# Moving VectorE's unit vectors, low halves and divisions across the maxima, and writing the slope tables in spread pieces

## The chip, the cores and the metric

The kernel runs on one core of one Trainium2 chip. The metric is the device time of one execution in microseconds (us), the median of several executions.

## The reference

Token embedding, one attention block with ALiBi slopes, two null keys and unit-length queries and keys, and one mixture-of-experts block, for 2 sequences of 2048 tokens. The change lies in the attention:

```python
q = (xn @ Wq).reshape(b, n, h, dh).transpose(0, 2, 1, 3)      # h = 16, dh = 64, n = 2048
k, v = jnp.split(x @ Wkv, 2, axis=-1)                         # reshaped alike, null keys put in front
q = _l2norm(q) * q_scale
k = _l2norm(k) * k_scale
sim = jnp.einsum('bhid,bhjd->bhij', q, k) * SCALE
bias = -jnp.abs(jcol[None, :] - irow[:, None])
sim = sim + slopes * bias
sim = jnp.where(causal, -neg, sim)
attn = jax.nn.softmax(sim, axis=-1)
out = jnp.einsum('bhij,bhjd->bhid', attn, v)
return out.transpose(0, 2, 1, 3).reshape(b, n, h * dh) @ Wout
```

## The kernel before

The attention runs through 16 pairs of heads, and the work of several pairs overlaps: while pair t is attended (scores, exponentials, sums, values), the maxima of the rows and the projections of the next pairs are computed in between. One plan gives each piece of work a planned time, and each engine issues its pieces in the order of those times; an engine never runs a later piece ahead of one that waits. For each group of two projected tiles (the last, of two rows, stands alone) the chain is: ScalarE squares and copies, VectorE sums the squares, GpSimd takes the inverse root, VectorE scales to unit vectors (`unit`), ScalarE writes their fp16 high half (`high`), VectorE writes the low half (`low`), TensorE transposes both (`turn`), ScalarE copies the result out (`keep`). VectorE also takes the maxima of each score unit (`max`, every 2 planned units, at 0.1 past the grid), divides the outputs (`divide`), and adds half of the probabilities' sums of the second row group. The slope tables that `max` adds are written by ScalarE, and VectorE adds the causal corner to them ahead of the first maxima of a pair.

Of the kernel before, what the change touches and what calls it, by code (L numbers as in the profile page):

```python
# [6 lines left out]
def lm_tower_kernel(nc, x, table, tok_bias, norm_g, norm_b, Wq, Wkv, q_scale, k_scale, null_kv, Wout,  # L7
# [8 lines left out]
    ALU = mybir.AluOpType  # L16
    ACT = mybir.ActivationFunctionType
# [6 lines left out]
    NN = null_kv.shape[1] // 2  # L24
# [3 lines left out]
    T = N // 128  # L28
    G = 4
    GW = G * 128  # L30
    NG = T // G
    NP = H // 2
# [8 lines left out]
    PAIRS = NB * NP  # L41
# [18 lines left out]
    PAIR = 2 * BLKS  # L60
# [8 lines left out]
    for it in range(T):  # L69
        a = it // G  # L70
# [6 lines left out]
    SLOTS = NG + 1  # L77
    last_unit = [max(n for n in range(UNITS) if units[n][0] // G == ig) for ig in range(NG)]
    WR = 512 + NN
# [8 lines left out]
    for n in range(PAIRS * PAIR):  # L88
        hd, ig, jt, _, _ = block_of(n % PAIR)
# [4 lines left out]
    for n in range(PAIRS * PAIR):  # L94
        hd, ig, jt, _, _ = block_of(n % PAIR)
# [6 lines left out]
    def at(time, kind, *which):  # L102
        plan.append((round(time, 4), len(plan), kind, which))
# [6 lines left out]
    def turn_of(time, most=2):  # L110
        if grid and grid[0] <= time < grid[0] + PAIR * PAIRS - 1:

            i = max(math.floor((time - grid[0] - 3.36) / CYCLE), 0)
            def room(i):
                near = sum(abs(other - (grid[0] + CYCLE * i + 3.1)) < 2.0 for other in taken)
                return most - kept_free.get(i, 0) - near

            while filled.get(i, 0) >= room(i) or grid[0] + CYCLE * i + 3 + 0.12 * filled.get(i, 0) < time:
                i += 1
            filled[i] = filled.get(i, 0) + 1  # L120
            return grid[0] + CYCLE * i + 3 + 0.12 * (filled[i] - 1)
        apart = 0.6 if time < 0 else 1.05
        for other in sorted(taken):
            if abs(other - time) < apart - 1e-6:
                time = other + apart
        taken.append(time)
        return time
# [8 lines left out]
    def embed(b, t0, step):  # L136

        lag = (2.6, 0.8) if b == 0 else (3.9, 1.2)
        for e in range(T // 2):
# [11 lines left out]
    halves, shifts = {}, {}  # L151

    LAGS = [dict(square=0.7, ssq=0.9, inv=1.0, unit=2.0, high=2.9, low=3.3, turn=5.55),
            dict(square=1.0, ssq=2.2, inv=3.4, unit=5.2, high=6.0, low=7.2, turn=8.0)]

    last_p = [-1000.0]

# [48 lines left out]
    wout_from, sums_at = [-1000.0], {}  # L206

    def attend(t, t0):
        for k in range(BLKS):
            at(t0 + 2 * k, "scores", t, k)  # L210
        for m in range(PAIR):
            at(t0 + m - 0.9 * (m % 2) + 0.8, "exp", t, m)
            at(t0 + m - 0.9 * (m % 2) + 2.6, "sum_p", t, m)
            at(t0 + CYCLE * (m // CYCLE + 1) + 1, "values", t, m)
        for ig in range(NG):
            k = last_block[ig]
            s0 = t0 + CYCLE * (k // 2 + 1) + (1.3 if k % 2 == 0 else 3.3)
            if k % 2:
                keep_free(PAIR // CYCLE * t + k // 2 + 1)
            sums_at[(t, ig)] = s0  # L220
            at(s0, "sums", t, ig)
            at(s0 + 0.8, "keep_l", t, ig)
            at(s0 + 0.8 + 0.1, "turn_l", t, ig)
            at(s0 + 2.5, "inv_l", t, ig)
            at(s0 + 2.5 + 0.1, "spread_l", t, ig)

            at(s0 + (8.0 if t < PAIRS - 1 else 10.8), "divide", t, ig)

    added = {}

    def write(t):
        for ig in range(NG):
            for k in range(G // 2):

                last = t == PAIRS - 1
                w0 = turn_of(max(sums_at[(t, ig)] + (14.9 if last else 9.1), wout_from[0] + (1.1 if last and ig == NG - 1 else 3.0)))
                wout_from[0] = w0
                at(w0, "wout", t, ig, k)
                at(w0 + 0.6, "add_o", t, ig, k)
                added[(t // NP, G // 2 * ig + k)] = w0 + 0.6  # L240
# [94 lines left out]
    s0 = turn_of(-20)  # L335
# [7 lines left out]
    t0 = max(shifts[(0, ig)] - 2 * blocks.index((ig, 0, 128, 0)) for ig in range(NG))  # L343
    grid.append(t0)
    for t in range(PAIRS):
        attend(t, t0 + PAIR * t)
        at(t0 + PAIR * t - 50.0 if t else -13.75, "tables", t)
        at(t0 + PAIR * t - 38.0 if t else -11.0, "tables_k", t)
    for t in range(PAIRS):
        write(t)  # L350
    for t in range(1, PAIRS):
# [61 lines left out]
    with ctx:  # L413
        def sb(name, shape, dt=fp32):
            return ctx.enter_context(nc.sbuf_tensor(name, shape, dt))

        def sem(name):
            return ctx.enter_context(nc.semaphore(name))
# [3 lines left out]
        mask_a = sb("mask_a", [128, 128 + NN], bf16)  # L422
        pos = sb("pos", [128, WR], fp16)
        tab_l = sb("tab_l", [128, 2, 2, 512], bf16)
        tab_r = sb("tab_r", [128, 2, 2, WR], bf16)
        key0 = sb("key0", [128, T, SLOTS])
        tab_k = sb("tab_k", [128, 2, T, SLOTS])
        tab_g = sb("tab_g", [128, 2, T])
        mask_k = sb("mask_k", [128, 256], bf16)
        mask_q = sb("mask_q", [128, 256], bf16)  # L430
        top_row = sb("top_row", [128, 128], fp16)
        slopes = sb("slopes", [128, H])
        back = sb("back", [128, H])
        key_pos = sb("key_pos", [128, TK])
        btab = sb("btab", [128, H, TK])
        group_pos = sb("group_pos", [128, T])
# [154 lines left out]
        ta_done = sem("ta_done")  # L591
        nk_in = sem("nk_in")
        tab_ready = sem("tab_ready")
        tabk_ready = sem("tabk_ready")
        a_ready = sem("a_ready")
        a_read = sem("a_read")
# [51 lines left out]
        def need(eng, s, n):  # L648
            if n > 0:
                eng.wait_ge(s, n)  # L650
# [325 lines left out]
        def _(act):  # L976
# [72 lines left out]
                need(act, o_read, o)  # L1049
                nc.scalar.activation(rl[:, :], shared_of("sums", t, ig)[:, :], ACT.Copy).then_inc(l_read, 1)  # L1050

            def tables(t):
                if t == 0:
                    act.wait_ge(c_pool, POOL_MASK[0])
                need(act, a_read, 2 * UNITS * (t - 1))
                for hd in range(2):
                    hh = 2 * (t % NP) + hd
                    slope = slopes[:, hh:hh + 1]
                    nc.scalar.activation(tab_l[:, t % 2, hd, :], pos[:, 0:512], ACT.Copy, scale=slope).then_inc(tab_ready, 1)
                    nc.scalar.activation(tab_r[:, t % 2, hd, :], pos[:, :], ACT.Identity, bias=back[:, hh:hh + 1], scale=slope).then_inc(tab_ready, 1)  # L1060

            def tables_k(t):
                if t == 0:
                    act.wait_ge(c_pool, POOL_ALL[0])
                need(act, aug_ready, NG * t)
                for hd in range(2):
                    hh = 2 * (t % NP) + hd
                    slope = slopes[:, hh:hh + 1]
                    nc.scalar.activation(tab_k[:, hd, :, :], key0[:, :, :], ACT.Copy, scale=slope).then_inc(tabk_ready, 1)
                    nc.scalar.activation(tab_g[:, hd, :], group_pos[:, :], ACT.Copy, scale=slope).then_inc(tabk_ready, 1)  # L1070

            def store_y(b, e):
                act.wait_ge(yt_ready, T // 2 * b + e + 1)
# [80 lines left out]
        def _(dve):  # L1154
# [7 lines left out]
            def link(ins):  # L1162
                dve.wait_ge(chain, step(ins))
# [74 lines left out]
            def low_(t, g):  # L1238
# [4 lines left out]
                else:  # L1243
                    nc.vector.tensor_tensor(blk[0:NN, (PG * t + g) % 2, 768:896], tqk[0:NN, (PG * t + g) % 2, 256:384],
                                            blk[0:NN, (PG * t + g) % 2, 256:384], ALU.subtract).then_inc(blk_ready, 1)

            def max_(t, n):
                it, c, k0, w, diag = units[n]
                if n == 0:
                    dve.wait_ge(tab_ready, 4 * (t + 1))  # L1250
                    need(dve, mk_ready, NG * t)
                    for hd in range(2):
                        link(nc.vector.tensor_tensor(tab_r[:, t % 2, hd, WR - 128 - NN:], tab_r[:, t % 2, hd, WR - 128 - NN:], mask_a[:, :], ALU.add))
                for hd in range(2):
                    tab = tab_r[:, t % 2, hd, WR - w:] if diag else tab_l[:, t % 2, hd, 0:w]
                    dve.wait_ge(a_ready, 2 * (UNITS * t + n) + hd + 1)
                    nc.vector.tensor_tensor_reduce(bank(A0 + hd)[:, 0:w], bank(A0 + hd)[:, 0:w], tab, 1.0, NEG, ALU.add, ALU.max,  # L1257
                                                   mx[:, hd, it, c:c + 1]).then_inc(a_read, 1)

            def shift(t, ig):  # L1260
                k = NG * t + ig
                its = slice(G * ig, G * ig + G)
                dve.wait_ge(a_read, 2 * (UNITS * t + last_unit[ig] + 1))
                if ig == 0:
                    dve.wait_ge(tabk_ready, 4 * (t + 1))
                nc.vector.tensor_tensor(mk[:, :, :, :], mx[:, :, its, :], tab_k[:, :, its, :], ALU.add).then_inc(mk_ready, 1)
                dve.wait_ge(mk_ready, k + 1)
                nc.vector.tensor_reduce(rowmax[:, :, :], mk[:, :, :, :], AX.X, ALU.max).then_inc(max_ready, 1)
                dve.wait_ge(max_ready, k + 1)
                need(dve, aug_tr, k - 1)  # L1270
                nc.vector.tensor_tensor(aug[:, k % 2, 0:2 * G].rearrange("p (a u) -> p a u", a=2), tab_g[:, :, its], rowmax[:, :, :], ALU.subtract).then_inc(aug_ready, 1)

            def keep_shift(t, ig):
                k = NG * t + ig
# [181 lines left out]
            for _, _, kind, which in plan:  # L1456
                if kind == "max":
                    max_(*which)
                elif kind == "shift":
                    shift(*which)  # L1460
                elif kind == "keep_shift":
# [363 lines left out]
```

## Time and profile before

| | before |
|---|---|
| time, median of 2 | 2621.15 us (2620.94 to 2621.36) |
| the profiled execution's own time | 2626.01 us |
| its span | 2624.3 us |
| TensorE matmul (PE) busy | 2262.9 us, 86% |
| VectorE (DVE) busy | 1813.6 us, 69% |
| GpSimd (POOL) busy | 1534.3 us, 58% |
| ScalarE (ACT) busy | 1420.0 us, 54% |
| DVE `low` line L1241, PE `turn` line L1573 on the chain that ended last | 3%, 3% |

The profile is one execution; busy times are the sums of the instructions of an engine, and a wait is the idle time of an engine ahead of an instruction, put down to the instruction that released it. The chain that ended last is followed back from the last instruction; its shares are shares of the span. PE holds 65% of it, DVE 16%, GpSimd 5%, ScalarE 3%, and 7% is time with no wait that the profile shows.

### The profile page before, as it was taken

The numbers are of one execution on the slowest core, as the hardware profiler recorded it, in microseconds if no ns is written. First come the engines' busy times: TensorE is split into PE (matmuls) and PEld (weight loads), VectorE is DVE, ScalarE is ACT, GpSimd is POOL, SyncE is SP. The second block draws the span as 40 slices with busy tenths as digits, with TensorE's granted clock in tenths as the row PEclk, the third lists the DMA queues.
The fourth block names the chain that finished last, engine by engine and source line by source line (L and its number), as shares of the span: only waits on it lengthen the run. The fifth ranks groups of instructions, "written<-read, shape, count | busy, mean of one in ns | idle before, by whom it ended". The sixth has DMA issues, their size and how long they took to land.

```text
span 2624.3 us, 51073 instructions
## 1 busy us (share of the span) xinstructions
PE 2262.9 (86%) x16362; PEld 1213.8 (46%) x16362; DVE 1813.6 (69%) x4953; ACT 1420.0 (54%) x3103; POOL 1534.3 (58%) x1621
## 2 busy tenths in 40 slices
PE   3788898989888987779899889898898988988898
PEld 2434444444444443344444444444444444447787
DVE  4667686767677776757777777767676768675555
ACT  3455565656555654546565656555655555444452
POOL 6365665656586655456565657475757566660624
PEclk9889999999999998889999999999999999999999
DMA  2000101010010010000101000000000000213554
GB/s 48 3 17 7 34 16 34 16 26 24 24 35 26 12 26 13 13 23 22 27 22 28 13 16 11 6 17 10 18 9 18 6 16 6 86 62 103 176 170 135
DMA packets 112405, 89.95 MB, mean 34 GB/s; under 512 B 53200, under 2 KB 96336, under 8 KB 112144
## 3 DMA queue, kind: packets, MB, share of 16 engines
q1 hardware_dynamic: 104464, 65.70, 9.3%
q0 software_dynamic: 7680, 20.98, 2.6%
q8 instruction: 137, 2.24, 0.4%
q14 instruction: 124, 1.02, 0.1%
HBM read 52.94 MB, written 33.29 MB: 33 GB/s over the span
## 4 chain that ended last, share of the span: by engine, by line
PE 65%; DVE 16%; issue 7%; POOL 5%; DMA 3%; ACT 3%; SPq 0%; POOLq 0%; DVEq 0%; ACTq 0%
PE ps L1634 16%; PE ps L1614 15%; PE ps L1564 8%; PE ps L1561 5%; DVE ps L1257 4%; PE ps L1587 4%; PE ps L1616 4%; PE ps L1573 3%; PE ps L1656 3%; DVE blk L1241 3%; PE ps L1644 2%; ACT probs L1043 2%; DVE acc L1297 2%; DVE tqk L1235 2%; PE ps L1721 1%
## 5 line engine op out<-in xcount | busy, mean ns | idle before, releaser
L909 POOL TENSOR_TENSOR acc<-acc,probs 128x512 f32<-128x512 f32 (+4 forms) x929 | 911.5, 981 | 316.2 <-ACT probs L1043 223.1
L1043 ACT ACTIVATE probs<-ps,btab 128x512 f32<-128x512 f32 (+4 forms) x1408 | 753.2, 586 | 449.5 <-PE ps L1616 255.2
L1257 DVE CUSTOM_DVE_ANT_0 ps<-ps,tab_l 128x512 f32<-128x512 f32 (+1 forms) x896 | 567.8, 675 | 354.3 <-PE ps L1587 352.3
L1634 PE MATMUL ps<-probs,arena 128*64 128x512 f32 (+4 forms) x2816 | 576.2, 522 | 12.2 <-ACT probs L1043 6.6
L1614 PE MATMUL ps<-arena 64*128 64x512 f16 (+4 forms) x4224 | 502.1, 343 | 35.9 <-ACT probs L1043 34.1
L1257 DVE CUSTOM_DVE_ANT_0 ps<-ps,tab_r 128x258 f32<-128x258 f32 (+2 forms) x512 | 208.3, 448 | 207.7 <-PE ps L1587 205.4
L1614 PEld LDWEIGHTS ps<-arena 64*128 64x128 f16 (+1 forms) x4224 | 145.3, 94 | 438.1 <-ACT probs L1043 199.2
L1634 PEld LDWEIGHTS ps<-probs,arena 128*64 128x64 f32 (+1 forms) x2816 | 171.3, 139 | 275.8 <-issue 235.6
L1564 PE MATMUL ps<-wqkv,xT 128*128 128x256 f32 (+1 forms) x1088 | 288.8, 389 | 0.0
L1587 PE MATMUL ps<-arena 64*128 64x512 f16 (+4 forms) x1408 | 242.8, 340 | 34.3 <-DVE mx L1257 30.7
L887 POOL TENSOR_SCALAR nsq<-ssq 128x8 f32<-128x8 f32 x144 | 48.8, 339 | 348.8 <-DVE ssq L1223 348.2
L1616 PE MATMUL ps<-arena,top_row 64*128 64x512 f16 (+4 forms) x1408 | 242.3, 340 | 0.0
L890 POOL TENSOR_TENSOR rnorm<-nsq,minus_half 128x8 f32<-128x8 f32 x144 | 225.5, 1566 | 12.0
L1297 DVE TENSOR_TENSOR acc<-acc,probs 128x512 f32<-128x512 f32 (+4 forms) x255 | 222.8, 874 | 1.6
L1573 PE MATMUL ps<-ident,blk 128*128 128x128 f16 x1024 | 91.7, 241 | 151.3 <-DVE blk L1241 149.8
L1023 ACT ACTIVATE arena<-ps 128x1024 f16<-128x1024 f16 x128 | 130.8, 1022 | 164.1 <-PE ps L1573 163.5
L1001 ACT ACTIVATE sq<-ps 128x256 f32<-128x256 f32 (+1 forms) x272 | 102.6, 377 | 183.5 <-PE ps L1564 179.3
L1257 DVE DVE_READ_ACCUMULATOR2_ANT mx<- 128x1 f32 x1408 | 197.0, 140 | 0.0
L1564 PEld LDWEIGHTS ps<-wqkv,xT 128*128 128x128 f32 (+1 forms) x1088 | 185.4, 191 | 20.6 <-issue 0.4
L1561 PE MATMUL ps<-wqkv,xnT 128*128 128x128 f32 x1024 | 178.7, 299 | 3.2 <-ACT tqk L1006 2.0
L1561 PEld LDWEIGHTS ps<-wqkv,xnT 128*128 128x128 f32 x1024 | 144.3, 197 | 54.3 <-issue 49.9
L909 POOL TENSOR_TENSOR acc<-probs 128x512 f32<-128x512 f32 x79 | 107.1, 1356 | 104.1 <-ACT probs L1043 99.8
(187 smaller groups left out, 2976.8 us busy)
## 6 DMA issues: line engine op xcount, KB each, us to landing
rl<-l_row SPq DMA_DIRECT2D x128, 128.0 KB, 3.0
x_rows<-arena SPq DMA_DIRECT2D x78, 128.0 KB, 2.6
tqk<-x_rows SPq DMA_DIRECT2D x78, 128.0 KB
y_rows<-arena SPq DMA_DIRECT2D x78, 128.0 KB
wqkv<-in_Wkv SPq DMA_DIRECT2D x32, 128.0 KB, 2.7
arena<-in_w SPq DMA_DIRECT2D x16, 256.0 KB, 4.0
out<-h SPq DMA_DIRECT2D x8, 512.0 KB, 3.4
wqkv<-in_Wq SPq DMA_DIRECT2D x16, 128.0 KB, 2.7
```

The lines of the kernel that those rows point to most:

```text
L890: pool.tensor_tensor(rnorm[0:rows, (PG * t + g) % 2, cs], nsq[0:rows, (PG * t + g) % 2, cs], minus_half[0:rows, cs], ALU.pow).then_inc(rno ...
L909: pool.tensor_tensor(a, probs[0:rows, (n - 2) % PB, 0:GW] if first else a, p, ALU.add).then_inc(sum_pool, 1)
L1043: nc.scalar.activation(probs[0:rows, n % PB, 0:w], bank(S0 + n % 2)[0:rows, 0:w], ACT.Exp, bias=btab[0:rows, hh, z:z + 1]).then_inc(exp_do ...
L1257: nc.vector.tensor_tensor_reduce(bank(A0 + hd)[:, 0:w], bank(A0 + hd)[:, 0:w], tab, 1.0, NEG, ALU.add, ALU.max, mx[:, hd, it, c:c + 1]).th ...
L1297: nc.vector.tensor_tensor(a, probs[0:rows, (n - 2) % PB, 0:GW] if first else a, p, ALU.add).then_inc(sum_dve, 1)
L1561: mm(o[:, 0:128], xnT[:, c, 128 * s:128 * s + 128], wqkv[:, r, c, 0:128], start=(c == 0), stop=(c == C - 1))
L1564: last = mm(o[0:rows, 128:384], xT[:, c, 128 * s:128 * s + rows], wqkv[:, r, c, 128:384], start=(c == 0), stop=(c == C - 1))
L1573: last = tr(dst[:, o:o + 128], blk[:, (PG * t + g) % 2, o:o + 128], ident16[:, :])
L1587: mm(bank(A0 + hd)[:, 0:w], s[HALF[hd], 0, 0, 128 * it:128 * it + 128], s[HALF[hd], 0, 1, k0:k0 + w], start=True, stop=True).then_inc(a_re ...
L1614: mm(bank(S0 + hd)[0:rows, 0:w], s[HALF[hd], kp, 1, j], s[HALF[hd], qp, 0, q], start=(kp == qp), stop=False)
L1616: last = mm(bank(S0 + hd)[0:rows, 0:w], top_row[HALF[hd], 0:rows], augq[r][HALF[hd], q], start=False, stop=not diag)
L1634: mm(bank(O0 + o % 2)[DH * hd:DH * hd + DH, c0:GW], vt[t % 2][0:rows, jt, hd, :], probs[0:rows, n % PB, 0:GW - c0], start=(jt == 0), stop= ...
```

## The change

In the plan for all pairs but the first, the inverse root, `unit`, `high` and `low` get planned times 0.3 to 0.4 units sooner; the transposes keep theirs. With the maxima at every even unit plus 0.1, `unit` and `low` then stand ahead of a maxima pair behind which they stood. `divide` is planned one unit sooner, and the output projection of the last row group 1.9 units later. The slope tables of a pair are written by ScalarE in four pieces, two units apart, instead of four in a row, and about 15 units sooner; the causal corner is added by VectorE in two pieces at times of their own instead of at the start of the first maxima; the small tables `tab_k` and `tab_g` get a second buffer and are written sooner.

```diff
@@ -151,7 +151,7 @@
     halves, shifts = {}, {}
 
     LAGS = [dict(square=0.7, ssq=0.9, inv=1.0, unit=2.0, high=2.9, low=3.3, turn=5.55),
-            dict(square=1.0, ssq=2.2, inv=3.4, unit=5.2, high=6.0, low=7.2, turn=8.0)]
+            dict(square=1.0, ssq=2.2, inv=3.0, unit=4.9, high=5.6, low=6.9, turn=8.0)]
 
     last_p = [-1000.0]
 
@@ -224,7 +224,7 @@
             at(s0 + 2.5, "inv_l", t, ig)
             at(s0 + 2.5 + 0.1, "spread_l", t, ig)
 
-            at(s0 + (8.0 if t < PAIRS - 1 else 10.8), "divide", t, ig)
+            at(s0 + (7.0 if t < PAIRS - 1 else 10.8), "divide", t, ig)
 
     added = {}
 
@@ -233,7 +233,7 @@
             for k in range(G // 2):
 
                 last = t == PAIRS - 1
-                w0 = turn_of(max(sums_at[(t, ig)] + (14.9 if last else 9.1), wout_from[0] + (1.1 if last and ig == NG - 1 else 3.0)))
+                w0 = turn_of(max(sums_at[(t, ig)] + (14.9 if last else 9.1 if ig < NG - 1 else 11.0), wout_from[0] + (1.1 if last and ig == NG - 1 else 3.0)))
                 wout_from[0] = w0
                 at(w0, "wout", t, ig, k)
                 at(w0 + 0.6, "add_o", t, ig, k)
@@ -344,8 +344,11 @@
     grid.append(t0)
     for t in range(PAIRS):
         attend(t, t0 + PAIR * t)
-        at(t0 + PAIR * t - 50.0 if t else -13.75, "tables", t)
-        at(t0 + PAIR * t - 38.0 if t else -11.0, "tables_k", t)
+        for hd in range(2):
+            for right in range(2):
+                at(t0 + PAIR * t - 65.6 + 2 * (2 * hd + right) if t else -13.75, "tables", t, hd, right)
+            at(t0 + PAIR * t - 53.0 + 2.0 * hd if t else -13.0, "mask_table", t, hd)
+            at(t0 + PAIR * t - 56.6 + 2 * hd if t else -11.0, "tables_k", t, hd)
     for t in range(PAIRS):
         write(t)
     for t in range(1, PAIRS):
@@ -424,8 +427,8 @@
         tab_l = sb("tab_l", [128, 2, 2, 512], bf16)
         tab_r = sb("tab_r", [128, 2, 2, WR], bf16)
         key0 = sb("key0", [128, T, SLOTS])
-        tab_k = sb("tab_k", [128, 2, T, SLOTS])
-        tab_g = sb("tab_g", [128, 2, T])
+        tab_k = sb("tab_k", [128, 2, 2, T, SLOTS])
+        tab_g = sb("tab_g", [128, 2, 2, T])
         mask_k = sb("mask_k", [128, 256], bf16)
         mask_q = sb("mask_q", [128, 256], bf16)
         top_row = sb("top_row", [128, 128], fp16)
@@ -591,6 +594,7 @@
         ta_done = sem("ta_done")
         nk_in = sem("nk_in")
         tab_ready = sem("tab_ready")
+        masked = sem("masked")
         tabk_ready = sem("tabk_ready")
         a_ready = sem("a_ready")
         a_read = sem("a_read")
@@ -1049,25 +1053,25 @@
                 need(act, o_read, o)
                 nc.scalar.activation(rl[:, :], shared_of("sums", t, ig)[:, :], ACT.Copy).then_inc(l_read, 1)
 
-            def tables(t):
+            def tables(t, hd, right):
                 if t == 0:
                     act.wait_ge(c_pool, POOL_MASK[0])
                 need(act, a_read, 2 * UNITS * (t - 1))
-                for hd in range(2):
-                    hh = 2 * (t % NP) + hd
-                    slope = slopes[:, hh:hh + 1]
+                hh = 2 * (t % NP) + hd
+                slope = slopes[:, hh:hh + 1]
+                if right:
+                    nc.scalar.activation(tab_r[:, t % 2, hd, :], pos[:, :], ACT.Identity, bias=back[:, hh:hh + 1], scale=slope).then_inc(tab_ready, 1)
+                else:
                     nc.scalar.activation(tab_l[:, t % 2, hd, :], pos[:, 0:512], ACT.Copy, scale=slope).then_inc(tab_ready, 1)
-                    nc.scalar.activation(tab_r[:, t % 2, hd, :], pos[:, :], ACT.Identity, bias=back[:, hh:hh + 1], scale=slope).then_inc(tab_ready, 1)
-
-            def tables_k(t):
+
+            def tables_k(t, hd):
                 if t == 0:
                     act.wait_ge(c_pool, POOL_ALL[0])
-                need(act, aug_ready, NG * t)
-                for hd in range(2):
-                    hh = 2 * (t % NP) + hd
-                    slope = slopes[:, hh:hh + 1]
-                    nc.scalar.activation(tab_k[:, hd, :, :], key0[:, :, :], ACT.Copy, scale=slope).then_inc(tabk_ready, 1)
-                    nc.scalar.activation(tab_g[:, hd, :], group_pos[:, :], ACT.Copy, scale=slope).then_inc(tabk_ready, 1)
+                need(act, aug_ready, NG * (t - 1))
+                hh = 2 * (t % NP) + hd
+                slope = slopes[:, hh:hh + 1]
+                nc.scalar.activation(tab_k[:, t % 2, hd, :, :], key0[:, :, :], ACT.Copy, scale=slope).then_inc(tabk_ready, 1)
+                nc.scalar.activation(tab_g[:, t % 2, hd, :], group_pos[:, :], ACT.Copy, scale=slope).then_inc(tabk_ready, 1)
 
             def store_y(b, e):
                 act.wait_ge(yt_ready, T // 2 * b + e + 1)
@@ -1244,13 +1248,16 @@
                     nc.vector.tensor_tensor(blk[0:NN, (PG * t + g) % 2, 768:896], tqk[0:NN, (PG * t + g) % 2, 256:384],
                                             blk[0:NN, (PG * t + g) % 2, 256:384], ALU.subtract).then_inc(blk_ready, 1)
 
+            def mask_table(t, hd):
+                dve.wait_ge(tab_ready, 4 * t + 2 * hd + 2)
+                tail = tab_r[:, t % 2, hd, WR - 128 - NN:]
+                nc.vector.tensor_tensor(tail, tail, mask_a[:, :], ALU.add).then_inc(masked, 1)
+
             def max_(t, n):
                 it, c, k0, w, diag = units[n]
                 if n == 0:
-                    dve.wait_ge(tab_ready, 4 * (t + 1))
+                    dve.wait_ge(masked, 2 * (t + 1))
                     need(dve, mk_ready, NG * t)
-                    for hd in range(2):
-                        link(nc.vector.tensor_tensor(tab_r[:, t % 2, hd, WR - 128 - NN:], tab_r[:, t % 2, hd, WR - 128 - NN:], mask_a[:, :], ALU.add))
                 for hd in range(2):
                     tab = tab_r[:, t % 2, hd, WR - w:] if diag else tab_l[:, t % 2, hd, 0:w]
                     dve.wait_ge(a_ready, 2 * (UNITS * t + n) + hd + 1)
@@ -1263,12 +1270,12 @@
                 dve.wait_ge(a_read, 2 * (UNITS * t + last_unit[ig] + 1))
                 if ig == 0:
                     dve.wait_ge(tabk_ready, 4 * (t + 1))
-                nc.vector.tensor_tensor(mk[:, :, :, :], mx[:, :, its, :], tab_k[:, :, its, :], ALU.add).then_inc(mk_ready, 1)
+                nc.vector.tensor_tensor(mk[:, :, :, :], mx[:, :, its, :], tab_k[:, t % 2, :, its, :], ALU.add).then_inc(mk_ready, 1)
                 dve.wait_ge(mk_ready, k + 1)
                 nc.vector.tensor_reduce(rowmax[:, :, :], mk[:, :, :, :], AX.X, ALU.max).then_inc(max_ready, 1)
                 dve.wait_ge(max_ready, k + 1)
                 need(dve, aug_tr, k - 1)
-                nc.vector.tensor_tensor(aug[:, k % 2, 0:2 * G].rearrange("p (a u) -> p a u", a=2), tab_g[:, :, its], rowmax[:, :, :], ALU.subtract).then_inc(aug_ready, 1)
+                nc.vector.tensor_tensor(aug[:, k % 2, 0:2 * G].rearrange("p (a u) -> p a u", a=2), tab_g[:, t % 2, :, its], rowmax[:, :, :], ALU.subtract).then_inc(aug_ready, 1)
 
             def keep_shift(t, ig):
                 k = NG * t + ig
@@ -1456,6 +1463,8 @@
             for _, _, kind, which in plan:
                 if kind == "max":
                     max_(*which)
+                elif kind == "mask_table":
+                    mask_table(*which)
                 elif kind == "shift":
                     shift(*which)
                 elif kind == "keep_shift":
```

## Rows read from the trace of the kernel before

**Rows 1.** Waits of PE, whole span: total us, times, longest us.

```profile
PE ps L1573 <- DVE blk L1241: 149.8, 73, 6.7
...
PE ps L1587 <- DVE mx L1257: 30.7, 31, 2.1
PE ps L1656 <- DVE otf L1309: 19.4, 15, 1.9
```

**Rows 2.** Timeline, 1506 to 1509 us: start, length, engine, line, idle before.

```profile
1506.02 0.68 DVE L1257 CUSTOM_DVE_ANT_0 ps<-ps,tab_l 128x512 f32<-128x512 f32 x1
...
1507.27 0.68 DVE L1241 TENSOR_TENSOR blk<-tqk,blk 128x512 f16<-128x512 f32 x1
...
1508.01 1.03 PE L1573 MATMUL ps<-ident,blk 128*128 128x128 f16 x8 [0.73 <-DVE blk L1241]
```

**Rows 3.** Waits from 200 to 2300 us: total us, times, longest us.

```profile
ACT blk L1013 <- DVE tqk L1235: 145.1, 90, 4.9
```

## The prediction

> Through the attention, which is nearly all of the span, TensorE sets the pace: it is busy 86% of the time and holds most of the chain that ended last. Its largest wait by far is that of the transposes for the low halves: 149.8 us in 73 waits, about 2.05 us each, nearly one for every group that is projected [rows 1]. TensorE does nothing else meanwhile, so these waits lie on the path.
>
> In the timeline VectorE begins a maxima pair at 1506.02 and the low half only at 1507.27; the transposes follow the low half [rows 2]. The change puts the low half ahead of that pair. It was ready to run (its inputs had been written before), so it can end about 1.25 us sooner, more where VectorE sat waiting for the pair's scores. At 1.25 us for each of 73 waits that is 91 us; all of the waits would be 150 us. I take 95 us. The earlier divisions can give back part of the 19.4 us that the output projection waits for them, say 10 us, and the spread tables a few us of ScalarE and VectorE at each pair's start, say 5 us in all. Against this, a maxima pair now stands behind a low half of 0.68 us, and the scores of the next maxima already wait 30.7 us for such pairs [rows 1, 2]; I charge 10 us. The sum is 100 us, which gives 2521 us.
>
> The strongest way to the other side: VectorE comes to the low half before ScalarE has written the high half. ScalarE now waits for the unit vectors 145.1 us in 90 waits, 1.6 us each [rows 3]; if that wait is passed on to VectorE, and through the maxima to TensorE, in each of the 73 groups, with nothing saved, the kernel takes about 2738 us. The unit vectors also move forward, which speaks against it.
>
> I predict 2521 us, with 2460 to 2580 us as the range. Faster by over 2% has a chance of 0.80, within 2% 0.16, slower by over 2% 0.04.

## The result and the profile after

| | before | after |
|---|---|---|
| time, median | 2621.15 us | 2538.99 us (2536.68 to 2541.31) |
| ratio, 95% interval | | 0.9687 (0.9645 to 0.9728) |
| the profiled execution's own time, its span | 2626.01, 2624.3 us | 2536.68, 2534.9 us |
| TensorE busy | 2262.9 us, 86% | 2238.6 us, 88% |
| TensorE idle (span less busy) | 361.4 us | 296.3 us |

The change took 82 us off, 3.1%. Timed again on another chip it took 2535.11 us against 2631.46 us there, 0.9645 (0.9621 to 0.967).

Two descriptions above were off. The transposes that [rows 1] show waiting 73 times are those of 128 full groups (1024 single transposes in eights), so 73 of 128 waited, not "nearly one for every group" as the prediction has it. And VectorE sums the probabilities of one head of a pair in the last of four row groups (of both heads in the last pair), not half of those of a second one.

The page after, its part 1 (busy time, share of the span, instructions):

```profile
PE 2238.6 (88%) x16362; PEld 1207.1 (48%) x16362; DVE 1824.6 (72%) x4953; ACT 1411.0 (56%) x3103; POOL 1526.0 (60%) x1621
```

The waits of TensorE after, whole span (total us, times, longest us):

```profile
PE ps L1623 <- ACT probs L1047: 130.5, 121, 4.1
...
PE ps L1596 <- DVE mx L1264: 24.0, 29, 1.7
PE ps L1582 <- DVE blk L1245: 18.4, 18, 3.0
...
PE ps L1643 <- DVE otf L1316: 8.3, 9, 2.1
```

The transposes' wait for the low halves (L1582, the L1573 of [rows 1]) fell from 149.8 to 18.4 us. The wait for scores of the next maxima fell a little, from 30.7 to 24.0 us, and the output projection no longer waits for a division ahead of its own line. But a new first row stands above them: the scores (L1623) wait 130.5 us for exponentials (L1047, which empty the banks that the scores write). The kernel before had 34.1 us of that:

```profile
PE ps L1614 <- ACT probs L1043: 34.1, 48, 1.4
```

So 131 us of one wait were taken away and 96 us of another came. The timeline after shows how, from 1574 to 1580 us (start, length, engine, line, and idle before it with its releaser):

```profile
1574.55 1.75 DVE L1239 TENSOR_TENSOR tqk<-tqk,rnorm 128x512 f32<-128x512 f32 x1
...
1576.33 0.63 ACT L1017 ACTIVATE blk<-tqk 128x512 f16<-128x512 f32 x1 [1.89 <-DVE tqk L1239]
...
1576.87 1.25 ACT L1047 ACTIVATE probs<-ps,btab 128x512 f32<-128x512 f32 x2
...
1578.17 0.82 PE L1623 MATMUL ps<-arena 64*128 64x512 f16 x6 [1.59 <-ACT probs L1047]
...
1579.36 0.68 DVE L1245 TENSOR_TENSOR blk<-tqk,blk 128x512 f16<-128x512 f32 x1
1579.36 1.13 PE L1665 MATMUL ps<-wo,otf 128*128 128x256 f32 x4
1579.96 0.69 DVE L1264 CUSTOM_DVE_ANT_0 ps<-ps,tab_l 128x512 f32<-128x512 f32 x1
...
1580.33 0.61 PE L1582 MATMUL ps<-ident,blk 128*128 128x128 f16 x8
```

The end of it is what was wanted: the low half (1579.36) stands ahead of the maxima (1579.96), and the transposes at 1580.33 do not wait. Its beginning was not: ScalarE stands 1.89 us at the high half (L1017), until VectorE has the unit vectors, and does the two exponentials only then, and TensorE stands 1.59 us for them. Before, the order on ScalarE was the other way round:

```profile
1501.66 1.27 ACT L1043 ACTIVATE probs<-ps,btab 128x512 f32<-128x512 f32 x2
...
1502.83 0.99 DVE L1235 TENSOR_TENSOR tqk<-tqk,rnorm 128x512 f32<-128x512 f32 x1
...
1503.59 0.82 PE L1614 MATMUL ps<-arena 64*128 64x512 f16 x6
...
1503.86 0.63 ACT L1013 ACTIVATE blk<-tqk 128x512 f16<-128x512 f32 x1 [0.92 <-DVE tqk L1235]
```

There ScalarE waits for the unit vectors too, but with the exponentials already done, so the scores start at 1503.59 with no wait. ScalarE's own waits for the unit vectors are much the same over the whole span, before and after:

```profile
ACT blk L1013 <- DVE tqk L1235: 155.3, 98, 4.9
```

```profile
ACT blk L1017 <- DVE tqk L1239: 147.2, 109, 4.5
```

By the plan, the high half moved from 9.0 to 8.6 units on the grid (for most groups from 9.12 to 8.72), and two exponentials stand at 8.8 and 8.9. Over the whole span, the scores' waits behind a pair of exponentials that directly followed a high half came to 13.5 us before and 106.0 us after.

### The profile page after: what moved, and what is told of

Same layout as the page of the kernel before. It is cut to its first block, busy times and chain, and to the rows that moved or that the text cites. A ratio compares the mean times of both kernels' runs of the same rounds, so it can differ in the third digit from the quotient of the medians.

```text
span 2534.9 us, 51058 instructions
## 1 busy us (share of the span) xinstructions
PE 2238.6 (88%) x16362; PEld 1207.1 (48%) x16362; DVE 1824.6 (72%) x4953; ACT 1411.0 (56%) x3103; POOL 1526.0 (60%) x1621
## 4 chain that ended last, share of the span: by engine, by line
PE 33%; POOL 9%; DVE 8%; issue 7%; DMA 5%; ACT 5%; SPq 1%; POOLq 0%; ACTq 0%; DVEq 0%
PE ps L1623 8%; PE ps L1643 7%; POOL acc L913 4%; ACT probs L1047 4%; PE ps L1573 3%; PE ps L1665 3%; PE ps L1625 2%; DVE tqk L1239 2%; PE ps L1596 2%; POOL rnorm L894 2%; PE ps L1730 2%; PE ps L1570 2%; DVE ps L1264 2%; PE ps L1716 2%; POOL x_rows L937 1%
## 5 line engine op out<-in xcount | busy, mean ns | idle before, releaser
L1047 ACT ACTIVATE probs<-ps,btab 128x512 f32<-128x512 f32 (+4 forms) x1408 | 752.7, 585 | 489.4 <-PE ps L1625 268.6
L1623 PE MATMUL ps<-arena 64*128 64x512 f16 (+4 forms) x4224 | 494.2, 339 | 134.6 <-ACT probs L1047 130.5
L1623 PEld LDWEIGHTS ps<-arena 64*128 64x128 f16 (+1 forms) x4224 | 144.2, 94 | 540.2 <-ACT probs L1047 325.5
L1573 PE MATMUL ps<-wqkv,xT 128*128 128x256 f32 (+1 forms) x1088 | 284.0, 384 | 0.0
L1596 PE MATMUL ps<-arena 64*128 64x512 f16 (+4 forms) x1408 | 240.6, 337 | 24.9 <-DVE mx L1264 24.0
L1304 DVE TENSOR_TENSOR acc<-acc,probs 128x512 f32<-128x512 f32 (+4 forms) x255 | 216.5, 849 | 1.6
L1573 PEld LDWEIGHTS ps<-wqkv,xT 128*128 128x128 f32 (+1 forms) x1088 | 182.1, 188 | 19.9 <-issue 0.4
L1239 DVE TENSOR_TENSOR tqk<-tqk,rnorm 128x512 f32<-128x512 f32 x144 | 154.3, 1071 | 39.7 <-POOL rnorm L894 39.4
L1027 ACT ACTIVATE arena<-ps 128x1024 f16<-128x1024 f16 x128 | 131.0, 1024 | 62.2 <-PE ps L1582 61.4
```

The costliest lines, as they stand in the source:

```text
L1047: nc.scalar.activation(probs[0:rows, n % PB, 0:w], bank(S0 + n % 2)[0:rows, 0:w], ACT.Exp, bias=btab[0:rows, hh, z:z + 1]).then_inc(exp_do ...
L1239: nc.vector.tensor_tensor(qk, qk, rnorm[0:rows, (PG * t + g) % 2, cs].unsqueeze(2).to_broadcast([rows, cs.stop - cs.start, DH]), ALU.mult) ...
L1304: nc.vector.tensor_tensor(a, probs[0:rows, (n - 2) % PB, 0:GW] if first else a, p, ALU.add).then_inc(sum_dve, 1)
L1573: last = mm(o[0:rows, 128:384], xT[:, c, 128 * s:128 * s + rows], wqkv[:, r, c, 128:384], start=(c == 0), stop=(c == C - 1))
L1596: mm(bank(A0 + hd)[:, 0:w], s[HALF[hd], 0, 0, 128 * it:128 * it + 128], s[HALF[hd], 0, 1, k0:k0 + w], start=True, stop=True).then_inc(a_re ...
L1623: mm(bank(S0 + hd)[0:rows, 0:w], s[HALF[hd], kp, 1, j], s[HALF[hd], qp, 0, q], start=(kp == qp), stop=False)
```

## The experiments

Each run was timed against the kernel before on its own chip: 2627.34 us there for the first four, 2631.46 us for the last two.

### The high half alone put back behind the exponentials

```diff
 # the changed kernel
-            dict(square=1.0, ssq=2.2, inv=3.0, unit=4.9, high=5.6, low=6.9, turn=8.0)]
+            dict(square=1.0, ssq=2.2, inv=3.0, unit=4.9, high=6.0, low=6.9, turn=8.0)]
```

> The changed kernel, with the high half alone put back to its old planned time (6.0 units after the projection instead of 5.6), so that ScalarE again does a pair of exponentials ahead of it; unit vectors, low halves and all else stay moved. Theory (the waits of the scores for the exponentials, 130.5 us after against 34.1 us before, come from the high half standing ahead of the exponentials and waiting there for the unit vectors): the scores' wait falls to 60 us or less, and the time to 2480 to 2515 us. Rival (TensorE, no longer waiting for low halves, runs into exponentials that are late for another reason, such as the order of VectorE or the ring of probabilities): the scores' wait stays above 100 us and the time within 15 us of the changed kernel's 2539 us.

Measured: 2500.13 us, 0.9514 (0.9485 to 0.9544). TensorE's waits in this run:

```profile
PE ps L1596 <- DVE mx L1264: 62.4, 65, 3.0
...
PE ps L1582 <- DVE blk L1245: 36.1, 42, 3.5
PE ps L1623 <- ACT probs L1047: 32.8, 47, 1.4
```

The scores' wait is back at 32.8 us; none of it follows a high half any more, and 20.9 us of it now follows a table piece. The rival falls. Of the 98 us that left this wait, 35 to 39 us came back as time (2500.13 us against the changed kernel's 2535.11 and 2538.99 us on other chips): the waits for maxima (62.4 us) and for low halves (36.1 us), both on VectorE, grew.

### The moved times alone

```diff
 # the kernel before
-            dict(square=1.0, ssq=2.2, inv=3.4, unit=5.2, high=6.0, low=7.2, turn=8.0)]
+            dict(square=1.0, ssq=2.2, inv=3.0, unit=4.9, high=5.6, low=6.9, turn=8.0)]
```

> The kernel before with the moved inverse root, unit vectors, high and low halves alone; divisions, tables, causal corner and the last projection of the outputs stay as before. Theory (the moved times are the main cause, and the scores' new wait is part of them): the transposes' wait falls from 149.8 us to 20 to 40 us, the scores' wait rises to about 110 us, and the time is 2545 to 2575 us. Rival (most of the gain is that of the divisions and the spread tables): the time is above 2590 us.

Measured: 2513.26 us, 0.9566 (0.9535 to 0.9597), 30 us or more below what the theory expected. The transposes waited 19.6 us and the scores 116.8 us, close to what was expected; the time was shorter than that of the whole change, which the two runs at the end take up. The output projection's own wait for a division, 19.4 us in [rows 1], was 0.3 us here, though no division was moved:

```profile
PE ps L1614 <- ACT probs L1043: 116.8, 129, 4.4
...
PE ps L1573 <- DVE blk L1241: 19.6, 18, 3.0
...
PE ps L1656 <- DVE otf L1309: 0.3, 1, 0.3
```

### All but the moved times

```diff
 # the changed kernel
-            dict(square=1.0, ssq=2.2, inv=3.0, unit=4.9, high=5.6, low=6.9, turn=8.0)]
+            dict(square=1.0, ssq=2.2, inv=3.4, unit=5.2, high=6.0, low=7.2, turn=8.0)]
```

> The changed kernel with the inverse root, unit vectors, high and low halves put back to their old times: divisions, spread tables, causal corner and the last projection of the outputs alone are changed. Theory: the transposes' wait stays above 120 us, the wait for the divided outputs is near zero as in the changed kernel, and the time is 2590 to 2620 us. Rival (most of the gain is that of these parts): the time is below 2570 us.

Measured: 2620.16 us, 0.997 (0.9954 to 0.9987). Its waits:

```profile
PE ps L1582 <- DVE blk L1245: 160.2, 73, 6.6
...
PE ps L1623 <- ACT probs L1047: 29.3, 42, 1.4
...
PE ps L1643 <- DVE otf L1316: 10.2, 7, 2.5
...
PE ps L1665 <- DVE otf L1316: 1.0, 3, 0.5
```

The earlier divisions nearly do away with the output projection's own wait (from 19.4 us in [rows 1] to 1.0 us; 10.2 us are left at another line), but the transposes wait as long as ever, and the time falls by 7 us. The gain of the change is not here.

### The low half alone moved

```diff
 # the kernel before
-            dict(square=1.0, ssq=2.2, inv=3.4, unit=5.2, high=6.0, low=7.2, turn=8.0)]
+            dict(square=1.0, ssq=2.2, inv=3.4, unit=5.2, high=6.0, low=6.9, turn=8.0)]
```

> The kernel before with the planned time of the low half alone moved, 6.9 units after the projection instead of 7.2: VectorE does it ahead of a maxima pair instead of behind, and ScalarE's order is that of before. Theory (the low half's place behind the maxima pair is what the transposes waited for): the transposes' wait falls from 149.8 us to below 60 us, the scores' wait stays near 34 us, and the time is 2510 to 2555 us, as good as the whole change or better. Rival (the low half can't run sooner unless the unit vectors and the high half do too): VectorE waits for the high half, the transposes' wait stays above 100 us, and the time is above 2590 us.

Measured: 2523.86 us, 0.9599 (0.9567 to 0.9632). TensorE's first waits, and VectorE's for the high half:

```profile
PE ps L1573 <- DVE blk L1241: 67.8, 54, 5.4
PE ps L1614 <- ACT probs L1043: 42.6, 59, 1.4
PE ps L1587 <- DVE mx L1257: 42.1, 67, 2.4
```

```profile
DVE blk L1241 <- ACT blk L1013: 49.0, 71, 0.7
```

One place in VectorE's order is worth 103 us, more than the whole change, though VectorE now stands for the high half 71 times, 0.7 us at most. The transposes' wait fell to 67.8 us, not quite to the 60 us expected.

### The changed kernel again, and with its tables put back in time

The first is the changed kernel as it is; the second has this edit:

```diff
-                at(t0 + PAIR * t - 65.6 + 2 * (2 * hd + right) if t else -13.75, "tables", t, hd, right)
-            at(t0 + PAIR * t - 53.0 + 2.0 * hd if t else -13.0, "mask_table", t, hd)
-            at(t0 + PAIR * t - 56.6 + 2 * hd if t else -11.0, "tables_k", t, hd)
+                at(t0 + PAIR * t - 50.0 if t else -13.75, "tables", t, hd, right)
+            at(t0 + PAIR * t - 43.95 if t else -13.0, "mask_table", t, hd)
+            at(t0 + PAIR * t - 38.0 if t else -11.0, "tables_k", t, hd)
```

> The changed kernel as it is, timed against the kernel before in the same rounds as the next run, since the moved times alone took 2513.26 us against the changed kernel's 2539 us. Theory (the tables, divisions and the last output projection, which alone took 7 us off, cost some 20 us when the times are moved too): the ratio stays at 0.966 to 0.971. Rival (the two were measured apart and are equal): the ratio is 0.955 to 0.960.

> The changed kernel with the slope tables, the causal corner and the small tables put back to the planned times of before (four table pieces in a row at 50 units ahead, the corner at the first maxima, the small tables at 38 units ahead); moved times, divisions and last output projection stay. Theory (spread table pieces that stand ahead of exponentials cost TensorE most of the difference; 14.4 us of the scores' waits follow such a piece): the ratio is 0.957 to 0.962. Rival (the divisions or the last output projection cost it, or nothing does): the ratio is within 0.002 of the changed kernel's in the same rounds.

Measured: 2535.11 us, 0.9645 (0.9621 to 0.967), and 2515.18 us, 0.9554 (0.9531 to 0.9578). The first lies between the two ranges, nearer the theory's; the second is a little lower than its theory's range. The tables' new places, the causal corner's and the small tables' with them, cost 20 us in this kernel. The scores' wait, of the changed kernel and of the one with the tables put back:

```profile
PE ps L1623 <- ACT probs L1047: 130.2, 123, 3.9
```

```profile
PE ps L1623 <- ACT probs L1047: 118.6, 133, 4.4
```

The spans differ by 17.1 us. That wait fell by 11.6 us, and TensorE was busy 7.5 us less (2224.3 against 2231.8 us); but the changed kernel's own two profiled executions differ by 6.8 us of busy time (2238.6 and 2231.8 us), so the 7.5 us are not clear of noise. Of the 11.6 us, 7.5 us are waits behind a table piece (14.3 against 6.8 us) and 10.5 us waits behind a high half, less what came elsewhere. The theory took most of the difference for waits behind table pieces; they are 7.5 us of it. How the tables make the waits behind the high halves longer was not tried.

## Why the prediction held, and where its sum was wrong

The main cause of the measured 82 us is the one predicted: the low half now stands ahead of a maxima pair on VectorE, and the transposes on TensorE no longer wait for it. That wait fell from 149.8 to 18.4 us, and with the low half's place alone moved the kernel took 2523.86 us against 2627.34 us, 103 us less. The divisions, tables, causal corner and last output projection, without the moved times of the inverse root, the unit vectors and the halves, brought 7 us.

The forecast was 2521 us, in a range of 2460 to 2580 us, with 0.80 on faster by over 2%; the time was 2538.99 us. The sum came near partly by luck, as its errors partly cancelled:

- **The wait that is removed, sized too small.** The prediction took 1.25 us (a maxima pair) for each of 73 waits, 91 us, plus a little. The measured drop is 131.4 us, 1.8 us for each.
- **What comes in its place, missed.** The step that failed is the one that read the moved chain on VectorE alone, and charged 10 us to the maxima behind the low half. That wait did not grow (30.7 to 24.0 us). The high half, on ScalarE, was moved too, by 0.4 units, and that carried it across a pair of exponentials. ScalarE runs its work in order: in one place it stood 1.89 us for the unit vectors with the exponentials behind it, and TensorE then 1.59 us. The scores' wait rose from 34.1 to 130.5 us. ScalarE did not wait longer for the unit vectors in all (155.3 us before, 147.2 us after, over the whole span); what changed is that exponentials now stand behind that wait. With the high half alone put back behind the exponentials, the scores' wait was 32.8 us and the kernel took 2500.13 us against 2627.34 us, ratio 0.9514. The prediction had the right row in hand, 145.1 us of ScalarE's waits for the unit vectors, but it let them reach TensorE through VectorE and the maxima, and only if nothing were saved. The Trainium skill, in "TensorE: Matmul & The Clock Gate", section "Architectural detail: the array is 16× 32×32, not 1× 128×128", says that the instruction queues of ScalarE and VectorE are strictly first in, first out; the trace agrees, with the 0.63 us copy and its 1.89 us wait standing ahead of two exponentials.
- **The spread tables, of the wrong sign.** They were given 5 us of gain. With the moved times in place, putting the tables and the corner back to their old times brought 2515.18 us against 2535.11 us for the change on the same chip: they cost 20 us. Some 12 us of it are TensorE's wait for exponentials; what the rest is stays open.
- **The divisions, not borne out.** 10 us were given. The projection's 19.4 us of wait for them went, and 8.3 us at a second line (5.4 us before) stay; but with the moved times alone, the divisions in their old places, that wait was 0.3 us already. The moved times alone gave a ratio of 0.9566 (0.9535 to 0.9597); with the divisions and the last output projection moved as well, and the tables in their old places, it was 0.9554 (0.9531 to 0.9578), no difference clear of noise.
- **TensorE's busy time, no term for it.** The same 16362 matmuls took 2238.6 us instead of 2262.9 us. That is 24.3 us of the 89.4 us by which the span fell (65.1 us are idle time). The mean granted clock rose from 0.960 to 0.968 of full speed.

The strongest way to the other side, 2738 us, asked that the low halves come no sooner and that VectorE pass ScalarE's waits for the unit vectors on to TensorE. VectorE's wait for the high half was 0.7 us at most even with the low half alone moved, so it did not come to that.

## What to carry to other kernels

When a chain over several engines is planned sooner, look at each of its steps at what it overtakes on its own engine; a step that waits for another engine must not be put ahead of work that is ready and that the pacing engine needs. Here one step of four (the low half, on VectorE), moved alone, took 103 us off, and another (the high half, on ScalarE) gave 96 us of waits back. A wait that is taken off the pacing engine can come back at the next thing that this engine waits for, so name that next wait before summing.

## What the runs showed of the hardware that was not expected

Short waits can cost TensorE more than their own length. Stretches of the kernel before, with the busy time of TensorE, its weight loads, VectorE, ScalarE and GpSimd, then the granted clock (1.00 is the 2.4 GHz level), the share of DMA and GB/s:

```profile
1504.00:1508.00 4.00, 1.98 (x12) 0.87 (x8) 4.00 (x8) 1.75 (x3) 2.22 (x2) 0.99 0.00 0
1508.00:1512.00 4.00, 3.99 (x22) 1.80 (x24) 2.04 (x7) 2.12 (x3) 0.34 (x1) 0.58 0.00 0
1512.00:1516.00 4.00, 4.00 (x27) 2.29 (x24) 3.27 (x6) 1.43 (x3) 2.06 (x2) 1.00 0.01 2
```

TensorE was busy 1.98 of 4 us, in a stretch where it waited 1.30 us for a division and then 0.73 us for a low half; in the next 4 us it was granted 0.58 on average, most of them at the 1.2 GHz level, though it was busy throughout, and then full speed again. What this costs shows in the score matmuls: six that took 0.82 us at 1503.59 took 1.46 us in the slow stretch.

```profile
1508.98 1.46 PE L1614 MATMUL ps<-arena 64*128 64x512 f16 x6
```

The Trainium skill, in "TensorE: Matmul & The Clock Gate", section "HAM oscillation — how this bites in real kernels", tells of a like case with longer waits, for DMA: a wait between stretches of matmuls brings the clock to half, and the matmuls behind it pay. Here the waits were 1.30 and 0.73 us, and for VectorE.

The same 16362 matmuls were 24.3 us shorter in the changed kernel, and 40.9 us (2222.0 us busy, granted clock 0.975) in the one with the moved times alone. The size fits the clock: a mean of 0.960 over 2624.3 us means some 210 us at the 1.2 GHz level, one of 0.968 over 2534.9 us some 162 us, and matmuls that run 48 us less at half speed come out about 24 us shorter, by estimate. What raised the clock is less clear. TensorE idled less than the 361.4 us of before in both (296.3 and 292.2 us), but idle time and busy time do not go in step: with the low half alone moved it idled 296.4 us, as in the changed kernel, and was busy 2230.5 us instead of 2238.6 us, and with the high half alone put back it idled least of all, 270.9 us, and was busy 2234.8 us. That fewer waits are the whole reason is not shown.
